# A macaron layer on one core: attention spread over 64 feed-forward steps, in place of 32, with its long blocks cut into parts

## What was changed

The list is made anew. A first pass over a batch's attention counts its "beats", a second one puts FFN pieces at them so that they come evenly until a goal: for batches 1 to 6, 64 steps (FFN 1 of batch b-1 and FFN 0 of batch b+1); for the first and the last batch, some 32. The stages `qkv out`, `exp`, `row max`, `max rows` and `y out` are split in parts with pieces between them. LayerNorm tiles are put beside the pieces (statistics, norm, turn and split 2, 1 and 1 pieces apart), and use one `xn` buffer and bank 3 alone, save in the first and the last call. The two `Yf` buffers become one. What is computed and the instructions for it stay the same.

```diff
+        def normalize(after, b, u, tiles):
+            stage = {}
+            for i, t in enumerate(tiles):
+                for n, name in zip(PACE, ("stats", "norm", "turn", "split")):
+                    stage.setdefault(3 * i + n, []).append((name, b, u, t))
+            for n in range(max(stage) + 1):
+                side.append((after, sorted(stage.get(n, []), key=lambda x: ("split", "turn", "norm", "stats").index(x[0]))))
...
+        def fill(n, light=True):
+            if goal["count"] is not None:
+                goal["count"] += n
+                return
+            now = max(at[0], goal["now"])
+            goal["now"] = now + (goal["end"] - now) * n / goal["beats"]
+            goal["beats"] -= n
+            while at[0] < round(goal["now"]):
+                piece(light)
+
+        def bank3(*stages):
+            while turned:
+                piece()
+            put(*stages)
...
+        def projections(b, hf):
+            for t in range(TT + 1):
+                if t < TT:
+                    until(("split", b, 1, t))
+                    put(("qkv", b, hf, t))
+                if t:
+                    put(("unit", b, hf, t - 1))
+                if t < TT:
+                    put(("qk out", b, hf, t))
+                fill(1)
+                if t == 0 and hf:
+                    bank3(("y turn", b, 0, 1))
+                if t < TT:
+                    put(("v out", b, hf, t))
+                if t == TT:
+                    fill(ENDS)
+                if t:
+                    put(("stack", b, hf, t - 1))
+                    fill(2)
+                    bank3(("stack turn", b, hf, t - 1), ("stack out", b, hf, t - 1))
+                else:
+                    fill(1)
+            fill(1)
+
+        def maxima(b, hf, h, w):
+            put(("scores max", b, hf, h))
+            for bank in range(3):
+                fill(w, False)
+                put(("row max", b, hf, h, bank))
+
+        def heads(b, hf, w):
+            for h in range(GH):
+                maxima(b, hf, h, PRELUDE * w)
+            put(("maxima", b, hf, 0))
+            fill(1)
+            bank3(("max rows", b, hf, 0))
+            fill(1)
+            put(("max rows copy", b, hf, 0))
+            for h in range(HH):
+                put(("scores", b, hf, h), ("exp", b, hf, h, 0))
+                fill(w)
+                put(("exp", b, hf, h, 1))
+                if h:
+                    bank3(("values", b, hf, h - 1))
+                fill(w)
+                put(("exp high", b, hf, h, 0))
+                if h:
+                    put(("y out", b, hf, h - 1))
+                fill(w)
+                put(("exp high", b, hf, h, 1))
+                if h:
+                    put(("y norm", b, hf, h - 1))
+                put(("exp low", b, hf, h, 0))
+                fill(w, False)
+                put(("exp low", b, hf, h, 1))
+                if h == GH:
+                    bank3(("y turn", b, hf, 0))
+                if h < GH:
+                    maxima(b, hf, GH + h, w)
...
+                fill(w)
...
+        for b in range(B):
+            if b:
+                normalize(at[0], b - 1, 2, (2, 3))
+            end = first_piece[b + 1, 0, STEPS - LEFT] if b + 1 < B else first_piece[b - 1, 1, STEPS - LEFT]
+            goal["count"] = 0
+            attention(b)
+            goal.update(now=at[0], end=end, beats=goal["count"], count=None)
+            attention(b)
...
+    LOAD, LEFT, PACE, PRELUDE, SCARCE, ENDS = 9, 3, (0, 2, 3, 4), 0.4, 0.8, 3
...
     def xn_of(b, u, t):
-        return 0 if early(b, u, t) else t % 2
-
-    def turn_bank(b, u, t):
-        return 2 if t % 2 and not early(b, u, t) and not (u == 2 and t < 2) else 3
+        return t % 2 if (b, u) in ((0, 0), (B - 1, 2)) else 0
...
-            def row_max(b, hf, h):
-                for bank, tiles in enumerate(QBANKS):
-                    wait("s1_ps", 3 * head_no(b, hf, h) + bank + 1)
-                    for t in tiles:
-                        ins = V_.tensor_reduce(mnegv[:, t, h:h + 1], ps(0, QSEG[t], (t + 1) * P), AX_X, ALU.max, negate=True)
-                    ins.then_inc(s["smax_done"], 1)
+            def row_max(b, hf, h, bank):
+                wait("s1_ps", 3 * head_no(b, hf, h) + bank + 1)
+                for t in QBANKS[bank]:
+                    ins = V_.tensor_reduce(mnegv[:, t, h:h + 1], ps(0, QSEG[t], (t + 1) * P), AX_X, ALU.max, negate=True)
+                ins.then_inc(s["smax_done"], 1)
```

More of the change, by code:

```diff
@@ L35 @@
 TH = S // 2
-QKV_UNITS = ((1, 2, 2, 3, 2), (1, 2, 2, 3, 3))
 GH = 4
@@ L100, in build @@
     PLO = halves("work", SW + SW // 2, SW // 2)
-    Yf = [w.rearrange("p (t h c) -> p t h c", t=TT, h=GH) for w in (words("work", 2 * SW, TT * P), xn[0])]
+    Yf = words("work", 2 * SW, TT * P).rearrange("p (t h c) -> p t h c", t=TT, h=GH)
     qs = [words("work", D * i, D) for i in range(2)]
@@ L201, in ffn_units @@
         return [u for u in units if u]
-    def early(b, u, t):
-        return t < 2 and ((b, u) == (1, 1) or (b > 1 and u == 0))
     def order():
         o = []
[L210 to L233, removed]
-            for hf in range(2):
[L235 to L350, removed]
@@ new lines, in order, with put @@
+        pieces = [piece for j in range(len(steps) + 2) for piece in ffn_units(j)]
+        first_piece = {}
+        for n, piece in enumerate(pieces):
+            for name, j in [stage for stage in piece if stage[0] == "gate"]:
+                first_piece[steps[j]] = n
+        at, goal, seen = [0], {"count": None}, {}
+        side = []
+        turned, held = [], [False]
+        def put(*stages):
+            if goal["count"] is not None:
+                return
+            for stage in stages:
+                seen[stage] = at[0]
+                o.append(stage)
+                held[0] = stage[0] == "values" or held[0] and stage[0] != "y out"
@@ new lines, in normalize, with beside @@
+        def normalize(after, b, u, tiles):
[5 more added lines that the diff above has]
+                side.append((after, sorted(stage.get(n, []), key=lambda x: ("split", "turn", "norm", "stats").index(x[0]))))
+        def beside():
+            if side and at[0] >= side[0][0] and not (held[0] and "turn" in [name for name, *_ in side[0][1]]):
+                _, stages = side.pop(0)
+                put(*stages)
+                turned[:] = [stage for stage in stages if stage[0] == "turn"]
@@ new lines, in piece @@
+        def piece(light=True):
+            if at[0] == len(pieces) or goal["count"] is not None:
+                return
+            for name, j in [stage for stage in pieces[at[0]] if stage[0] == "gate"]:
+                b, f, i = steps[j]
+                while i % HC == 0 and ("split", b, 2 * f, 2 * (i // HC) + 1) not in seen:
+                    _, stages = side.pop(0)
+                    put(*stages)
+            put(*pieces[at[0]])
+            at[0] += 1
+            for name, j in [stage for stage in pieces[at[0] - 1] if stage[0] == "residual"]:
+                b, f, i = steps[j]
+                th = i // HC
+                if f == 0:
+                    normalize(at[0] + 1, b, 1, (2 * th, 2 * th + 1))
+                elif b + 2 < B:
+                    normalize(at[0] + LOAD, b + 2, 0, (2 * th, 2 * th + 1))
+            if True:
+                beside()
@@ new lines, in fill, with until @@
+        def fill(n, light=True):
+            if goal["count"] is not None:
+                goal["count"] += n
+                return
+            now = max(at[0], goal["now"])
[6 more added lines that the diff above has]
+                piece()
+            put(*stages)
+        def until(stage):
+            while stage not in seen and goal["count"] is None:
+                piece()
@@ new lines, in maxima @@
+        def maxima(b, hf, h, w):
[32 more added lines that the diff above has]
+                    maxima(b, hf, GH + h, w)
+                    if h == GH - 1:
+                        put(("maxima", b, hf, 1))
+                        fill(1)
+                        bank3(("max rows", b, hf, 1))
+                        fill(1)
+                        put(("max rows copy", b, hf, 1))
+                fill(w)
+            fill(1)
+            if hf == 0:
+                bank3(("values", b, hf, HH - 1))
+                fill(1)
+                put(("y out", b, hf, HH - 1), ("y norm", b, hf, HH - 1))
@@ new lines, in out @@
+        def out(b):
+            put(("out part", b, 0))
+            bank3(("values", b, 1, HH - 1))
+            fill(1)
+            put(("y out", b, 1, HH - 1), ("y norm", b, 1, HH - 1), ("out part", b, 1))
+            fill(1)
+            bank3(("y turn", b, 1, 1))
+            put(("out part", b, 2))
+            fill(1)
+            for t in range(TT - 1):
+                put(("out", b, t), ("out residual", b, t))
+            fill(1)
+            if goal["count"] is None:
+                normalize(at[0], b, 2, (0, 1))
```

(105 more changed lines are left out.)

## The computation

```python
# x: (8, 512, 512) f32; 16 heads of 32; hidden width 2048
def ffn(x):      # w_gate, w_up: (2048, 512), w_down: (512, 2048)
    return (silu(x @ w_gate.T) * (x @ w_up.T)) @ w_down.T

def attn(x):     # w_qkv: (512, 1536), w_out: (512, 512)
    q, k, v = split_heads(x @ w_qkv)
    q, k = unit_norm(q), unit_norm(k)            # x * rsqrt(sum(x*x) + 1e-6)
    q, k = rope_on_even_heads(q), rope_on_even_heads(k)
    logits = einsum("bshd,bthd->bhst", q, k) * q_gain[None, :, None, None]
    p = softmax(where(causal, logits, lowest), axis=-1)
    return einsum("bhst,bthd->bshd", p, v).reshape(B, S, D) @ w_out

x = x + 0.5 * ffn(layernorm(x))
x = x + attn(layernorm(x))
x = x + 0.5 * ffn(layernorm(x))
```

## Baseline

| | |
|---|---|
| median of 3 runs | 2972.65 us (2969.37 to 2973.32) |
| profiled execution: time, span | 2971.11 us, 2969.4 us |
| PE, matmul | 2807.3 us busy, 95% of the span |
| PEld, weight load | 2054.7 us, 69% |
| DVE | 1805.1 us, 61% |
| ACT | 1222.2 us, 41% |
| POOL | 403.7 us, 14% |
| share of PE in the chain that ended last | 69% (DVE 15%, ACT 8%, issue 5%) |

### One profiled run, no edit

How to read it: one execution, slowest core, us unless ns; L and a number is a source line. 1 busy time by engine, 2 the same in 40 slices (tenths; PEclk the granted TensorE clock), 3 DMA queues, 4 the chain that set the end, 5 groups by cost and what they waited for, 6 DMA issues and landing times.

```text
span 2969.4 us, 56575 instructions
## 1 busy us (share of the span) xinstructions
PE 2807.3 (95%) x23744; PEld 2054.7 (69%) x23744; DVE 1805.1 (61%) x4156; ACT 1222.2 (41%) x2218; POOL 403.7 (14%) x438
## 2 busy tenths in 40 slices
PE   4699999999999999999999999999999999999999
PEld 4576666667777677676776667766677667767666
DVE  8755775775457754666546665477554775457643
ACT  5233653552236522454225542355323552236522
POOL 0102203110022000220002200202002110022000
PEclk8799999999999999999999999999999999999999
DMA  6000000000000000000000000000000000000000
GB/s 242 15 1 1 2 1 1 8 8 15 1 1 16 1 15 1 1 16 1 15 1 1 15 15 1 1 2 15 15 1 1 9 8 15 1 1 9 1 8 15
DMA packets 15485, 37.30 MB, mean 13 GB/s; under 512 B 1408, under 2 KB 1408, under 8 KB 14720
## 3 DMA queue, kind: packets, MB, share of 16 engines
q1 hardware_dynamic: 15232, 33.70, 3.2%
HBM read 25.31 MB, written 8.39 MB: 11 GB/s over the span
## 4 chain that ended last, share of the span: by engine, by line
PE 69%; DVE 15%; ACT 8%; issue 5%; POOL 3%; DMA 0%; ACTq 0%; SPq 0%; DVEq 0%
PE psum L843 21%; PE psum L845 20%; PE psum L844 20%; ACT arena L567 4%; DVE mneg L755 4%; DVE arena L777 3%; ACT arena L563 2%; PE psum L886 1%; PE psum L947 1%; PE psum L992 1%; DVE arena L710 1%; PE psum L951 1%; PE psum L1005 1%; POOL rn L453 1%; DVE arena L706 1%
## 5 line engine op out<-in xcount | busy, mean ns | idle before, releaser
L843 PE MATMUL psum<-arena,WG 128*128 128x256 f16 x2048 | 559.9, 273 | 1.4 <-DVE arena L699 1.4
L843 PE MATMUL psum<-arena,WU 128*128 128x256 f16 x2048 | 560.0, 273 | 0.0
L844 PE MATMUL psum<-arena,WU 128*128 128x256 f16 x2048 | 559.9, 273 | 0.0
L845 PE MATMUL psum<-arena,WG 128*128 128x256 f16 x2048 | 559.9, 273 | 0.0
L844 PE MATMUL psum<-arena,WG 128*128 128x256 f16 x2048 | 559.8, 273 | 0.0
L845 PE MATMUL psum<-arena,WU 128*128 128x256 f16 x2048 | 559.8, 273 | 0.0
L579 ACT ACTIVATE arena<-psum,tscale 128x256 f32<-128x256 f32 x512 | 242.4, 473 | 653.4 <-PE psum L845 652.9
L704 DVE SCALAR_TENSOR_TENSOR arena<-arena,psum 128x256 f32<-128x256 f32 x512 | 213.7, 417 | 447.0 <-ACT arena L579 446.4
L843 PE MATMUL psum<-WD,arena 128*128 128x512 f16 x1024 | 389.2, 380 | 32.4 <-DVE arena L710 32.4
L585 ACT ACTIVATE arena<-arena 128x256 f16<-128x256 f32 x512 | 213.2, 416 | 435.9 <-DVE arena L706 433.6
L845 PE MATMUL psum<-WD,arena 128*128 128x512 f16 x1024 | 388.5, 379 | 0.0
(11 more groups left out here) (142 smaller groups left out, 4664.2 us busy)
## 6 DMA issues: line engine op xcount, KB each, us to landing
arena<-in_L_attn_x SPq DMA_DIRECT2D x16, 512.0 KB, 3.7
out<-arena SPq DMA_DIRECT2D x16, 512.0 KB, 2.8
arena<-in_L_ffn_w_gate SPq DMA_DIRECT2D x4, 1024.0 KB, 9.4
arena<-in_L_ffn_w_up SPq DMA_DIRECT2D x4, 1024.0 KB, 8.7
WD<-in_L_ffn_w_down SPq DMA_DIRECT2D x4, 1024.0 KB, 10.7
arena<-in_L_attn_w_qkv SPq DMA_DIRECT2D x1, 3072.0 KB, 20.9
WQ<-in_L_attn_w_out SPq DMA_DIRECT2D x1, 1024.0 KB, 23.1
ropet<-rope_table SPq DMA_DIRECT2D x1, 128.0 KB, 2.3
```

The costliest lines, as they stand in the source:

```text
L843: T_.matmul(o, lhs(0), rhs(0), start=first, stop=False)
L844: T_.matmul(o, lhs(0), rhs(1), start=False, stop=False)
L845: return T_.matmul(o, lhs(1), rhs(0), start=False, stop=last)
```

## A guess before measuring

PE bounds the kernel nearly everywhere, so only its idle time can change: 45 us from six middle rounds plus 9 from the first attention's end and last rounds, 2972.65 - 54, about 2918 us, range 2893 to 2950.

## Timing with the edit

Change in run time: -1.7%.

The kernel took 2920.07 us (2919.15 to 2920.76) where the kernel before took 2972.24: a ratio of 0.9826, 95% interval 0.9809 to 0.9843, or 52 us less. The profiled execution spans 2917.4 us where it spanned 2969.4. First the page after, its totals and the lines of its costliest groups that changed.

A forecast was written before the change was run, and what follows sets the result against it.

The forecast's parts named there:

- VectorE's load: Head work loads VectorE 85%, FFN alone 37%, the round 60%; spreading attention over 64 steps evens it out.
- one piece between the maxima and their turn: In attention, one FFN piece placed there covers PE waits of half a microsecond.
- 37.6 us of PE's waits: In some five and a half rounds, PE waits this long for VectorE work queued behind attention blocks.
- The middle rounds: Six rounds, each with 10.5 us of PE idle time, lose about 7.5 us each, 45 us.
- The first and last rounds: The end of the first attention and the last rounds give 9 us together, despite only some 32 steps.
- The way to the other side: PE waits some 2.3 us at each of twelve LayerNorm tiles a round: about 3070 us; slower by over 0.2%: 0.08.

## Afterwards

### Why the prediction was right on the time, and where its steps missed

**The outcome.** The prediction was 2918 us, the kernel took 2920.07. PE bounds the kernel, its instructions stayed the same, and the gain is idle time of PE in the middle rounds: that held. A round of one batch went from 355.9 to 345.7 us, and PE's waits in it from 10.6 to 2.5 us. That the total came out within 3 us of the forecast is in part luck, as two of its terms missed in opposite directions.

**The main cause, and the part of it that the prediction had wrong.** The main cause is two things together: attention over 64 steps, so that PE has other work while attention's own chain runs, and the exponentials cut, so that the feed-forward tile's high part need not stand behind them on ScalarE. The prediction put the gain down to VectorE's load, 85% in one half of a round and 37% in the other, which the spread over 64 steps would even out. These two figures are those of the most and the least loaded stretch of 35 us in a round, and not of its halves; over 140 us the kernel before has VectorE busy 97.27 and 65.23 us, 69% and 47% (the third number):

```profile
910.00:1050.00 140.00, 132.87 (x1237) 94.38 (x1236) 97.27 (x232) 73.76 (x123) 21.84 (x22) 1.00 0.03 9
1050.00:1190.00 140.00, 140.00 (x1085) 106.29 (x1083) 65.23 (x152) 35.07 (x78) 4.40 (x8) 1.00 0.03 9
```

And an even load is not enough. With attention over 64 steps and the blocks whole VectorE was busy 82.21 and 79.18 us in the same two stretches, nearly even, and the kernel took 2988.9 us. In the new list two things were needed together, and each of them alone leaves the kernel slower than the 2970 us of the kernel before:

| attention over | blocks cut | blocks whole |
|---|---|---|
| 64 steps | 2920.07 us, 345.7 a round | 2988.9 us, 357 a round |
| 48 steps | 2951.92 us, 350.5 a round | not tried |
| 32 steps | 3022.33 us, 362.2 a round | 3033.85 us, 362 to 365 a round |

The kernel before, with a list of its own, had 355.9 us a round. The cuts are worth 69 us at 64 steps and 11.5 us at 32; the spread is worth 102 us with the blocks cut and 45 us with them whole. Some 7.4 of the 11.5 us (and so of the gap between 102 and 45 too) are three rounds of the kernel with 32 steps and whole blocks in which the mean granted clock was 0.99 and not 1.00; at the full clock its round took 362.43 us, against 362.18 with the blocks cut, so at 32 steps the cuts are worth some 0.3 us a round.

The cut that counts is that of the exponentials. With attention over 64 steps and the exponentials of a head put back as one block, the kernel took 3059.37 us; with only the row maxima put back, 2922.25 us. In the first of these kernels the y output of the head before also stands behind the exponentials and not ahead of them, so the 139 us are not the exponentials' alone; with all blocks whole the loss is 69 us. The trace of the kernel with all blocks whole at 64 steps shows how a whole block hurts while VectorE is only 59% busy. Four exponentials hold ScalarE for 3.3 us; the high part of an FFN hidden tile stands behind them, its low part on VectorE behind the exponentials' own low parts, and the down product on PE waits about 1 us, 43 times in 1940 us. In the changed kernel the same high part slips in between, as its ScalarE timeline shows (start us, us):

```profile
1293.78 0.78 ACT L613 ACTIVATE arena<-psum,lnbias,hscale 128x512 f32<-128x512 f32 x1 [1.10 <-PE psum L1044]
1294.45 0.41 ACT L637 ACTIVATE arena<-arena 128x256 f16<-128x256 f32 x1
1294.76 0.98 ACT L613 ACTIVATE arena<-psum,lnbias,hscale 128x768 f32<-128x768 f32 x1
```

L637 is the high part, L613 the exponentials. The Trainium skill (TensorE: Matmul & The Clock Gate, "Architectural detail: the array is 16× 32×32, not 1× 128×128") says that ScalarE and VectorE take their instructions in strict order and that only TensorE may pull weight loads ahead. The trace of the kernel with whole blocks agrees: the high part was ready at 1779.34 us and began at 1782.62.

The length of the block does not decide by itself. Whole, the same exponentials cost PE 8.4 us a round in this wait at 64 steps, 3.0 us in the kernel before, and 1.1 us at 32 steps in the new list. So it must also count where the links of the feed-forward chain fall beside the block, and no run takes that apart.

The spread counts for another wait, that of attention on itself. With the blocks cut and 32 steps, the down product's wait for the low part was gone, but PE waited 5.4 us a round for the stacked tiles and 2.5 us for the maxima; from 560 to 2500 us these two waits are 47.8 us at 32 steps, 11.1 at 48 and none at 64. Too few pieces stood between one link of that chain and the next. The prediction also held that one piece between the maxima and their turn covers waits of half a microsecond. At 32 steps, where the list puts fewer than one piece at a beat, that was not enough: the wait was 2.5 us a round, up to 1.8 at once, where the kernel before had 2.0 and 0.5.

The prediction named 37.6 us of PE's waits, all on the low part, the maxima and the stacked tiles. Another 10.7 us of the 59.4 in that stretch was the product with V, which waited for the low part of a LayerNorm tile to be read out of its PSUM bank. It was not in the forecast, it is gone at 64 steps with the blocks cut or whole, and at 48 steps it was there with 8.9 us.

**The middle rounds, expected to give 45 us, gave 60.6.** The prediction took 7.5 of 10.5 us idle from each of six rounds. The idle time fell by 8.0 us a round, which is as forecast, but the round fell by 10.2. The missing 2.2 us was in PE's busy time, 345.28 to 343.05 us a round with the same instructions. A matmul of 256 columns is shown as 273 ns long while the next one starts some 109 ns after it. So when PE stops for a wait, the first 0.16 us of the stop counts as busy. A round before had 19 waits and now has 5, and 14 x 0.16 = 2.2 us. This is an estimate, and other rounds bear it out in part: with 15 waits (64 steps, blocks whole) it gives 343.05 + 1.6 = 344.65 us busy against 344.53 measured, with 21 waits (32 steps, blocks cut) 345.6 against 346.75. The Trainium skill (Trainium Kernel Development and Optimization, "Performance Expectations") warns that matmul busy time is a poor measure of how near a kernel is to its limit, since matmuls are pipelined; here the row undercounted the idle time by a fifth of the gain.

**The first and last rounds, expected to give 9 us, cost 8.6.** Their attention has only some 32 steps after the change too. The stretch to the end of the first attention took 2.7 us longer, the round with 32 steps 237.2 us in place of 234.8, the end 3.5 us longer. The prediction saw idle time there and took part of it as gain. At this density the cuts give nothing: the round with 32 steps took 235.6 us in the kernel whose blocks are whole, 1.6 us less than with them cut (its row is below: the length, then PE's busy time). And between 120 and 200 us the new list made the down product wait 11.6 us for the low part, where it had waited 6.9. PE's idle time outside the long rounds rose from 98.4 to 110.8 us. The two missed terms, 15.6 us too little and 17.6 us too much, cancelled, which is why the total was so near.

```profile
2604.79:2840.36 235.57, 219.31 (x1962) 155.83 (x1963) 156.74 (x374) 114.64 (x199) 45.52 (x46) 1.00 0.01 4
```

**The way to the other side did not come.** The prediction feared 2.3 us of waiting at each LayerNorm tile, since the tiles now share one buffer and one bank. From 560 to 2500 us no matmul of such a tile's turn waits for its norm; one bank 3 wait, for the maxima's turn behind a tile's split, takes 3.8 us in six times. PE's waits for such a tile's low part are 5.8 us there in all, fewer than the 10.7 of the kernel before. But the rest of the new list, without the spread and the cuts, is no gain: with 32 steps and whole blocks it took 3033.85 us, against 2969.84 for the list before. Which part of it costs that, the tiles or the way pieces are dealt out, was not tried.

### What to carry to other kernels

When several engines walk one list in order, ask of each link in the bounding engine's chain what stands ahead of it on the other engines; a long block there can cost time at a low average load, and here four exponentials of 3.3 us did, 8.4 us in a round of 356.5, on a ScalarE that was 41% busy. The same block cost 1.1 us a round at 32 steps, so look at the places and not at the length alone. Cutting blocks and thinning out the side work are not two separate gains to be added: take each back alone before believing that one of them is the cause. And idle time read from TensorE's busy row came out too small here, by about the tail of one matmul, 0.16 us, for each wait; count the waits beside it. Last, before two runs are compared, look at the granted clock of each round: 7.4 us of a difference of 11.5 stood there.

### What the runs showed that I had not expected

Moving attention work without changing it spans 139 us of time: 2920.07 to 3059.37 us, with the same instructions on each engine. The spread alone, which evens VectorE out to 59% and 57% of two neighbouring stretches of 140 us, gave 2988.9 us, slower than before. And the cut of four row maxima, 1.7 us of VectorE in one piece, is worth nothing (2922.25 against 2920.07 us), while putting back that of 3.3 us of ScalarE cost 139 us with the y output moved behind it, and 69 us with all blocks whole. At 32 steps all the cuts together were worth some 0.3 us a round.
